# Q and K stacks stored in the order in which attention reads them, and a mask loaded once per batch

### What does this kernel compute?

```python
# first block
scores = jnp.einsum('bhqd,bhkd->bhqk', q / math.sqrt(HEAD_DIM), k)
scores = scores + attention_bias
scores = jnp.where(src_mask, -jnp.inf, scores.astype(jnp.float32))
probs = jax.nn.softmax(scores, axis=-1).astype(v.dtype)
ctx = jnp.einsum('bhqk,bhkd->bhqd', probs, v)
# second block
scores = jnp.einsum('bhqd,bhkd->bhqk', Q, K) / np.sqrt(D_HEAD)
scores = jnp.where(causal, scores, -jnp.inf)
attn = jax.nn.softmax(scores, axis=-1)
ctx = jnp.einsum('bhqk,bhkd->bhqd', attn, V)
```

### What does the change do?

A projection stores q and k as stacks, one block of 128 rows for each batch and head, in the order of the four groups; each half is therefore written twice. Attention loads a head's stack with one DMA of 512 KB for q and one for k, into one of two buffers, during the iteration before (units 10, 15, 20 and 25 in attention 0; units 12 to 15 in attention 1). The loop over iterations becomes a loop over runs of four (attention 0, one batch) or two (attention 1) unrolled iterations, the first and the last run standing outside it. The mask is loaded and made once per run in attention 0.

```diff
-        self.qk = [{n: dram(f"{n}{layer}", [B * D, S]) for n in ("qh", "ql", "kh", "kl")} for layer in range(2)]
+        self.qk = [{n: dram(f"{n}_stack_rows{layer}", [B * H, P, S]) for n in "qk"} for layer in range(2)]
...
-        q_stack = sb("q_stack", [P, HG, S], F32R)
-        k_stack = sb("k_stack", [P, HG, S], F32R)
+        q_stack = sb("q_stack", [P, 2, HG, S], F32R)
+        k_stack = sb("k_stack", [P, 2, HG, S], F32R)
...
+        RUN = 2 if causal else G
+        RUNS = NBG // RUN
...
-                body(eng, 0, True, False)
-                with eng.Fori(1, NBG - 1) as it:
-                    body(eng, it, False, False)
-                body(eng, NBG - 1, False, True)
+                for g in range(RUN):
+                    body(eng, 0, g, g == 0, False)
+                with eng.Fori(1, RUNS - 1) as r:
+                    for g in range(RUN):
+                        body(eng, r, g, False, False)
+                for g in range(RUN):
+                    body(eng, RUNS - 1, g, False, g == RUN - 1)
...
-                def load_head(it, j):
-                    for group in range(4):
-                        part = slice(DH * group, DH * (group + 1))
-                        rows = bass.ds(it * P + DH * j, DH)
-                        q = qk["qh" if group < 2 else "ql"]
-                        k = qk["kh" if group % 2 == 0 else "kl"]
-                        sp.dma_start(q_stack[part, j, :].bitcast(F32), q[rows, :]).then_inc(qk_in[j], DMA)
-                        sp.dma_start(k_stack[part, j, :].bitcast(F32), k[rows, :]).then_inc(qk_in[j], DMA)
+                def load_head(it, g, j):
+
+                    for stack, name in ((q_stack, "q"), (k_stack, "k")):
+                        sp.dma_start(stack[:, g % 2, j, :].bitcast(F32), qk[name][it * HG + j, :, :]
+                                     ).then_inc(qk_in[j], DMA)
...
-                    sp.wait_ge(scored, (it - 1) * U + U - NU + 2 * WIDE * (j + 1))
+                    sp.wait_ge(scored, (it - 1) * U + 2 * WIDE * (j + 1))
...
-                            if u >= U - NU and u % 4 == 0 and not last:
-                                next_head(it + 1, (u - (U - NU)) // 4)
+                            if PIECES < u <= PIECES + HG and not last:
+                                next_head(it + 1, g + 1, u - PIECES - 1)
...
-                        if u in (29, 31) and not last:
-                            next_head(it + 1, (u - 29) // 2)
-                        if u in (1, 3) and not first:
-                            next_head(it, 2 + (u - 1) // 2)
+                        if u % 5 == 0 and u >= 10 and u < 10 + 5 * HG and not last:
+                            next_head(it + 1, g + 1, u // 5 - 2)
...
-                        if u == 8 and not last:
-
-                            sp.wait_ge(mask_made, KT * (it + 1))
-                            load_mask(it + 1)
+                        if u == 8 and g == 1 and more_runs(r):
+
+                            sp.wait_ge(mask_made, KT * (r + 1))
+                            load_mask(r + 1)
...
-                        if u % 8 >= 6 and not causal and not last:
+                        if u % 8 >= 6 and not causal and g == RUN - 1 and more_runs(r):
...
-                rows = bass.ds(b * D + P * (i % 4), P)
-                for part, src in (("h", out_h), ("l", out_l)):
-                    sp.dma_start(qk["qk"[i // 4] + part][rows, TB * half:TB * (half + 1)],
+                heads = bass.ds(b * H + HG * (i % 4), HG)
+                sources = (out_h, out_h, out_l, out_l) if i < 4 else (out_h, out_l, out_h, out_l)
+                for group, src in enumerate(sources):
+                    sp.dma_start(qk["qk"[i // 4]][heads, DH * group:DH * (group + 1), TB * half:TB * (half + 1)],
                                  src[:, i % 2, :]).then_inc(qk_stored[i % 2], DMA)
```

More of the change, by code:

```diff
@@ L496, in attention @@
         stored = [sem(f"attended_stored{i}") for i in range(2)]
-        QK_DMAS = 8
+        QK_DMAS = 2
+        RUN = 2 if causal else G
+        RUNS = NBG // RUN
         PIECES = 11 if causal else 5
@@ L501, in attention, with more_runs @@
         WEIGHT = (6, 7)
+        def more_runs(r):
+            return not (isinstance(r, int) and r == RUNS - 1)
         def ahead_of(it, u, by):
@@ L550, in load_bias, with load_mask @@
                                  ).then_inc(bias_in[u % 4], DMA)
-                def load_mask(it):
-                    sp.dma_start(mask_u8[:, :, :].bitcast(I32), self.ins["mask"][it // G].rearrange("(t p) k -> p t k", p=P)
+                def load_mask(b):
+                    sp.dma_start(mask_u8[:, :, :].bitcast(I32), self.ins["mask"][b].rearrange("(t p) k -> p t k", p=P)
                                  ).then_inc(mask_in, DMA)
@@ L562, in store, with next_head @@
                                  result[:, number % 2, :]).then_inc(stored[number % 2], DMA)
-                def next_head(it, j):
-                    sp.wait_ge(scored, (it - 1) * U + U - NU + 2 * WIDE * (j + 1))
+                def next_head(it, g, j):
+                    sp.wait_ge(scored, (it - 1) * U + 2 * WIDE * (j + 1))
                     apart(sp)
-                    load_head(it, j)
+                    load_head(it, g, j)
                 def next_values(it):
@@ L573, in next_values, with body @@
                     load_values(it)
-                def body(sp, it, first, last):
+                def body(sp, r, g, first, last):
+                    it = r * RUN + g
                     for u in range(U):
                         if causal:
-                            if u >= U - NU and u % 4 == 0 and not last:
-                                next_head(it + 1, (u - (U - NU)) // 4)
+                            if PIECES < u <= PIECES + HG and not last:
+                                next_head(it + 1, g + 1, u - PIECES - 1)
                             if u % NU == PIECES:
@@ L612, in _ @@
                 for j in range(HG):
-                    load_head(0, j)
+                    load_head(0, 0, j)
                     if j < 2:
@@ L628, in _, with scores @@
             def _(pe):
-                def scores(it, u, number):
+                def scores(r, g, it, u, number):
                     phase, pair, j, half = place(u)
@@ L634, in scores @@
                     need(pe, biased, number - 1)
-                    if not causal and j == 0:
-                        pe.wait_ge(mask_made, it * KT + tile + 1)
+                    if not causal and g == 0 and j == 0:
+                        pe.wait_ge(mask_made, r * KT + tile + 1)
                     bank = SCORES[u % 2]
@@ L643, in scores @@
                     for i, (at, to) in enumerate(spans):
-                        mm = pe.matmul(psum[:, bank + i, 0:to - at], q_stack[:, j, P * tile:P * (tile + 1)],
-                                       k_stack[:, j, at:to], start=causal, stop=True)
+                        mm = pe.matmul(psum[:, bank + i, 0:to - at], q_stack[:, g % 2, j, P * tile:P * (tile + 1)],
+                                       k_stack[:, g % 2, j, at:to], start=causal, stop=True)
                     mm.then_inc(scored, 1)
@@ L690, in weigh, with body @@
                             mm.then_inc(weighted, 1)
-                def body(pe, it, first, last):
+                def body(pe, r, g, first, last):
+                    it = r * RUN + g
                     for u in range(U):
@@ L695, in body @@
                         if not (last and u + SCORE >= U):
-                            scores(*ahead_of(it, u, SCORE))
+                            over, g2 = divmod(g + (u + SCORE) // U, RUN)
+                            scores(r + over, g2, *ahead_of(it, u, SCORE))
                         if u % NU < PIECES:
@@ L703, in _ @@
                 for u in range(SCORE):
-                    scores(0, u, u)
+                    scores(0, 0, 0, u, u)
                 turns(body)(pe)
@@ L742, in invert, with body @@
                     dve.reciprocal(inverse[:, u % 8:u % 8 + 1], total[:, u % 8:u % 8 + 1]).then_inc(inverted, 1)
-                def body(dve, it, first, last):
+                def body(dve, r, g, first, last):
+                    it = r * RUN + g
                     for u in range(U):
@@ L789, in take_result, with body @@
                                    bias=v_bias[:, bass.ds(it, 1)]).then_inc(result_out, 1)
-                def body(act, it, first, last):
+                def body(act, r, g, first, last):
+                    it = r * RUN + g
                     for u in range(U):
@@ L820, in normalise, with make_mask @@
                                        1.0, ALU.mult, ALU.mult).then_inc(normed, 1)
-                def make_mask(it, tile):
+                def make_mask(b, tile):
                     if tile == 0:
-                        pool.wait_ge(mask_in, DMA * (it + 1))
+                        pool.wait_ge(mask_in, DMA * (b + 1))
                     apart(pool)
@@ L827, in make_mask, with body @@
```

(11 more changed lines are left out.)

### Where does the old version spend its time?

The page is one execution under the profiler, slowest core; times in us unless marked ns, Lnnn a source line. Parts: engine busy times, 40 slices in busy tenths (PEclk is TensorE's granted clock), DMA queues, the critical chain, the costliest instruction groups (busy, mean ns, idle before and its releaser), DMA issues. The chain is left out here.

```text
span 4783.5 us, 86103 instructions
## 1 busy us (share of the span) xinstructions
PE 4223.2 (88%) x25673; PEld 3134.0 (66%) x25832; DVE 2683.7 (56%) x5784; ACT 2082.8 (44%) x3805; POOL 1527.5 (32%) x1666
## 2 busy tenths in 40 slices
PE   2777789999899888779999997989999977999999
PEld 1556656666566555568888885766556546888887
DVE  6777467777677666543333324338888864333332
ACT  1222256666666666521211112228888852211111
POOL 3121045555455444322222210005555531111111
PEclk6888899999999999889999998999999988999999
DMA  3444488888988888520100004455544531010000
GB/s 121 134 141 140 159 257 256 267 280 257 274 269 268 266 241 243 192 93 27 49 29 27 29 9 163 171 163 120 124 116 117 132 110 65 27 49 29 29 27 18
DMA packets 351344, 656.52 MB, mean 137 GB/s; under 512 B 40644, under 2 KB 172228, under 8 KB 351048
## 3 DMA queue, kind: packets, MB, share of 16 engines
q1 hardware_dynamic: 351176, 654.30, 45.1%
HBM read 528.31 MB, written 125.85 MB: 137 GB/s over the span
## 5 line engine op out<-in xcount | busy, mean ns | idle before, releaser
L819 POOL TENSOR_SCALAR normal<-weights,inverse 128x1024 f32<-128x1024 f32 (+7 forms) x1024 | 953.2, 933 | 1010.7 <-DVE inverse L742 824.1
L766 ACT ACTIVATE weights<-shifted,least 128x1024 f32<-128x1024 f32 (+7 forms) x1024 | 986.1, 963 | 330.7 <-DVE least L723 255.3
L663 PE MATMUL psum<-ident,normal 128*128 128x128 f32 x6400 | 945.4, 285 | 165.8 <-DVE turned L736 103.6
L663 PEld LDWEIGHTS psum<-ident,normal 128*128 128x128 f32 x6400 | 714.2, 143 | 507.9 <-issue 162.9
L723 DVE CUSTOM_DVE_ANT_0 shifted<-psum,bias 128x1024 f32<-128x1024 f32 x512 | 625.2, 1221 | 329.8 <-DMA bias<-bias 213.2
L1750 DVE TENSOR_TENSOR ff_act_l<-ff_act_full,ff_act_h 128x512 fp32r<-128x512 f32 x256 | 220.3, 861 | 990.0 <-POOL ff_act_h L1718 989.9
L1686 ACT ACTIVATE ff_act_full<-psum,ff_b 128x512 f32<-128x512 f32 x256 | 176.3, 689 | 1240.5 <-PE psum L92 1240.5
L644 PE MATMUL psum<-k_stack,q_stack 128*128 128x512 f32 (+3 forms) x1792 | 694.5, 460 | 13.5 <-DMA k_stack<-kl 10.4
L736 DVE COPY turned<-psum 128x512 f32<-128x512 f32 (+3 forms) x960 | 559.0, 582 | 198.6 <-PE psum L663 189.6
L777 ACT ACTIVATE turned<-psum 128x512 f32<-128x512 f32 x832 | 490.6, 590 | 281.9 <-PE psum L663 280.7
L1718 POOL TENSOR_SCALAR ff_act_h<-ff_act_full 128x512 fp32r<-128x512 f32 x256 | 165.4, 646 | 1257.4 <-ACT ff_act_full L1686 1257.3
(11 more groups left out here) (195 smaller groups left out, 5671.3 us busy)
## 6 DMA issues: line engine op xcount, KB each, us to landing
bias<-bias SPq DMA_DIRECT2D x512, 512.0 KB, 4.5
q_stack<-qh SPq DMA_DIRECT2D x256, 128.0 KB, 4.4
k_stack<-kh SPq DMA_DIRECT2D x256, 128.0 KB, 4.7
k_stack<-kl SPq DMA_DIRECT2D x256, 128.0 KB, 5.0
q_stack<-ql SPq DMA_DIRECT2D x256, 128.0 KB, 4.8
qh<-out_h SPq DMA_DIRECT2D x64, 256.0 KB, 2.1
ql<-out_l SPq DMA_DIRECT2D x64, 256.0 KB, 2.4
kh<-out_h SPq DMA_DIRECT2D x64, 256.0 KB, 2.1
```

The lines of the kernel that those rows point to most:

```text
L663: mm = pe.transpose(psum[:, turn_bank(u, half), at:at + P], normal[:, u % SLOTS, P * k:P * (k + 1)], ident[:, :])
L766: act.activation(weights[:, u % SLOTS, 0:n], shifted[:, u % SLOTS, 0:n], ACT.Exp, bias=least[:, u % 8:u % 8 + 1], scale=-1.0, accum_out=to ...
L819: pool.tensor_scalar(normal[:, u % SLOTS, 0:n], weights[:, u % SLOTS, 0:n], inverse[:, u % 8:u % 8 + 1], 1.0, ALU.mult, ALU.mult).then_inc ...
```

### How long did it take before?

| what | value |
|---|---|
| time, median of 3 | 4794.2 us (4790.37 to 4811.13) |
| the profiled execution's own time, its span | 4783.5 us |
| busy over the span | PE 88%, DVE 56%, ACT 44%, POOL 32% |
| DMA | 656.52 MB, mean 137 GB/s |
| attention 0, 620 to 2000 us | PE busy 349.08 of 380, 370.86 of 400, 546.03 of 600 us; granted clock 0.96 |
| DVE `shifted` waiting for `bias`, 620 to 2000 us | 203.3 us in 71 waits, longest 6.6 |
| q and k loads | 4 x 256 issues of 128 KB, median 4.4 to 5.0 us to landing |
| bias loads | 512 issues of 512 KB, median 4.5 us to landing |
| PE waiting for `k_stack`, whole kernel | 23.0 us in 3 waits |
| DMA in the three slices of the second projection (2870 to 3229 us) | 163, 171, 163 GB/s, share about 0.5 |

### Did it help?

Change in run time: +14.4%.

The changed kernel takes 5497.8 us (median of 4 runs, 5494.8 to 5504.65) against 4802.7 us of the kernel before in the same comparison: a ratio of 1.1442, 95% interval 1.1415 to 1.1469. It is slower by about 695 us. The profiled executions have spans of 5493.0 and 4783.5 us, 709.5 us apart.

What follows compares the result with a forecast made beforehand. TensorE was taken to bound the first attention's calm part, and the load burst its iteration boundaries. The sum was 4794 - 113 + 18 + 5 - 5, near 4700 us, range 4660 to 4765.

Steps and rivals of the forecast that it cites:

- The second stands at half DMA share and has room: Second projection: storing twice as much of q and k, 33.5 MB more, fits, though output buffers may wait a little: plus 5 us.
- The doubled stores by themselves: Both projections store 33.5 MB more each; only the second was given a cost, 5 us for waits on its output buffers.
- The prediction's strongest slower case: Doubled stores hold up both projections by 7 us in each of 16 blocks, attention stays load-bound: about 4840 us; slower 0.04.
- The burst at the boundary: First attention: 32 loads of 128 KB at each iteration's end cost 7.5 us; removing them at 15 boundaries saves 113 us at most.
- 18 us of remaining waits: First attention: short waits for bias remain while heads load, 1.2 us per iteration, 18 us in all.
- 306 GB/s: First attention: rate of fully busy DMA engines, from 269 GB/s at a share of 0.88; an iteration would need 287 GB/s.
- Attention 1 without a gain: Second attention: it hardly waits for q and k, so the change brings no gain there.
- A quicker start of the attention stages: Start of the attention stages: quicker after the change, giving 5 us back.
- the forecast 95: First attention: expected gain, 113 us at most from the boundaries less 18 us of remaining bias waits.

### Why was the prediction wrong?

The prediction was 4700 us, between 4660 and 4765, faster with a chance of 0.88. The kernel took 5497.8 us. The main cause is the shape of the projections' q and k stores: each of them goes to four blocks of 32 rows and moves at 102 GB/s with a DMA share of 0.26, the equivalent of four busy engines out of sixteen. With nothing changed but the order of rows within a stack, so that a store goes to 16 blocks instead of 4 (its slowest dimension, the outermost count of its pattern), the kernel took 4724.6 us, 773 us less, and traffic with these stores reached 404 GB/s in a burst; with 8 blocks it took 4887.8 us, at 203 GB/s.

This agrees with the Trainium skill, page "DMA: Bandwidth & Descriptors", section "Why a DMA increments its semaphore by 16 and not by 1". It says that a DMA is split over the largest number of engines, at most 16, that divides the slowest dimension of both its sides; here those are 4 and 128, which gives 4. The trace agrees, with shares of 0.26, 0.53 and 1.05 and 102, 203 and 404 GB/s for counts of 4, 8 and 16; it shows no engine by itself, only this mean share and the rate.

Point by point:

- **"The second stands at half DMA share and has room": the step that failed.** The prediction priced the doubled stores of the second projection by bytes against the mean DMA share, put 5 us for them, and gave the first projection no price. The mean share does not tell how much of it one transfer can reach. What the trace showed of the old stores, 128 evenly spaced rows each, didn't carry over to the new ones, whose DRAM side had become four blocks; the diff showed that, and the prediction read only the byte count from it. A step of the projection (one block of 128 features for 512 positions) went to 10.3 us, set by 1.049 MB at 102 GB/s, while its twelve matmuls end after 5.4 us; in the kernel before such a step of the second projection takes 2.72 us. The stages with the first and the second projection lost 381.5 and 476.8 us, 858 us in all. With the kernel before storing each part once but into four blocks, the time was 5078.6 us and these stages lost 295 us, so this shape costs even without the doubling.
- **The doubled stores by themselves cost 84 us, not 5.** With stores to 16 blocks ScalarE still waits 272.9 us for its two output buffers, against 25.4 us in the kernel before. The prediction named this wait and made it too small. Even by bytes there was no room: in the steps of the kernel before the stores already move 203 GB/s at a share of 0.55 (2996.5 to 3005 us), and twice that is more than a full share. With 16 blocks these steps run at a share of 0.94 and 294 GB/s and take 3.55 us instead of 2.72.
- **The prediction's strongest slower case had the right mechanism and the wrong size.** It had the doubled stores holding up both projections by 7 us in each of 16 blocks, 112 us, and attention staying bound by its loads, for 4840 us. The sum is not complete: 4794 and 112 make 4906, and it doesn't say where the 66 us between come from. The stores held up the two stages by 858 us, 54 us a block, while attention did gain.
- **The burst at the boundary: right, and undersized.** The prediction took one iteration of the first attention, 85.1 us with a burst of loads for the next at its end, as typical and expected back 113 us less 18 us of remaining waits. Attention 0 became 160.6 us shorter. In the kernel before the mask load of one iteration and that of the fourteenth after it were issued at 613.33 and 1846.72 us, a mean of 88.1 us for an iteration, the last three of them 93 to 95 us long; the sampled one was among the short ones. After the change mask loads eight iterations apart are issued at 1062.02 and 1687.63 us, a mean of 78.2 us, so 15 boundaries at 9.9 us give 149 us; the other 12 us were not traced. The 18 us of remaining waits came to 4.5 us: that is all that is left of waits for a DMA from 1000 to 2200 us. Between 1000 and 1400 us 293 GB/s move at a share of 0.85, where the prediction had taken 306 GB/s for the most the engines could do. How much of the 160 us is due to the 12 mask loads left out and how much to the spread of the head loads was not separated.
- **Attention 1 without a gain: right.** It and the last feed-forward took 11.8 us more, the same with stores to 16 blocks. With the kernel before storing into four blocks, its attention unchanged, they took 6.3 us more, so not all of it need come from the new attention. Each figure is from one execution, and the runs don't say why.
- **A quicker start of the attention stages, 5 us: right, once the stores are fast.** Before the first matmul of the two attentions TensorE waited 14.62 and 10.41 us for the k stack in the kernel before, 21.87 and 18.10 us in the changed one, and 11.86 and 8.46 us, 4.7 us less than before, with stores to 16 blocks.

The slower TensorE clock in the projections (granted 0.69 to 0.73 over a stretch, 0.52 while a step's matmuls run) accompanies the loss rather than causing it: the matmuls of a step end 3.3 us before the stores let the next eviction start, even at that clock.

With the row order as the only difference the kernel lies inside the forecast range, at 4724.6 us, a ratio of 0.9852 (0.9813 to 0.9891) to the kernel before. That is partly luck: there attention 0 gave back 157 us, 62 more than the forecast 95, and the stages with the doubled stores cost 84 us, 79 more than the forecast 5, so that two errors nearly cancel.

### What carries over to other kernels?

Before pricing a transfer by its bytes, write down the slowest dimension of both sides: a store that spreads 128 partitions over four blocks moved at a quarter of the rate here (102 against 404 GB/s), and the mean DMA share before the change doesn't warn of it. Flat transfer rates at a low share (here 0.26 and 0.53), with the compute engine waiting for a buffer, are the mark of it in this case's profiles. Where the order of rows is free, as it is along a summed dimension, choose it so that the store keeps a slowest dimension of 16, as here, or of the 128 rows of before. A half-busy share is no room when a change doubles just the traffic that makes it up. And take the mean over all iterations, not one, when sizing a stall.

### What was not expected of the hardware?

- The rate followed the count of the slowest dimension: 102, 203 and 404 GB/s for 4, 8 and 16, with pieces of 2 KB in all three.
- A slow store also holds up what comes after it in SyncE's queue. In the changed kernel issuing a store of `out_l` to the q stacks took 2.30 us in the median, where it took 0.60 us with the same bytes in 16 blocks, and in the kernel before the issue of a store of q or k 0.33 to 0.43 us; and the 1 MB loads of x landed after 13.2 to 13.4 us in the median, where they had taken 6.0 to 6.5.
- 293 GB/s, mostly loads of 512 KB, ran in attention at a share of 0.85 with hardly a wait for them, and 404 GB/s moved at full share in a burst with stores to 16 blocks: the 306 GB/s that the prediction had worked out from the share of before was not a ceiling. Rate over share isn't fixed, though: over the steps of the second projection the same stores moved 294 GB/s at 0.94.
